# Three powers from one POOL instruction, weights scaled to 16-bit integers, and new orders on four engines

## Chip, core and metric

The kernel runs on one core of a Trainium2 chip. The metric is device time in microseconds (us) of one execution, the median over several; less is better. Five engines run their own instruction streams and meet at semaphores: PE (matmul), DVE (vector), ACT (activation), POOL (GpSimd) and SP, which here only issues DMAs.

## What is computed

16 samples of 128 rows by 256 columns go through a LoRA-adapted linear layer and a feed-forward block with quantized weights and activations; the input is added at the end.

```python
def bit_linear(x, w):                       # activation_quant: 8 bits by row; weight_quant: -1, 0, 1
    return einsum('bsh,oh->bso', activation_quant(x), weight_quant(w))
def weight_quant(w):
    scale = 1.0 / clip(mean(abs(w)), EPS, None)
    return clip(round(w * scale), -1.0, 1.0) / scale

y = x @ W.T + scalings[i] * (x @ A[i].T) @ Bm[i].T          # i: the sample's adapter
gate, up = bit_linear(y, w_gate), bit_linear(y, w_up)       # 256 -> 1024
a = up * square(relu(gate))
a = a * rsqrt(mean(square(a), -1) + LN_EPS) * subln_weight
return x + bit_linear(a, w_down)                            # 1024 -> 256
```

## The kernel before

One sample is one tile (128 partitions); 16 tiles go through a pipeline of single instructions. All orders are written out by hand: each engine's block calls its helpers in the order in which they run, with semaphore waits between.

**Weights (the first 20 us).** SP loads gate, up and down as six halves (`n` = 0, 1, 2 for the matrix, `h` for the half). Each half goes through three steps: the sum of magnitudes (`sum_abs`, ACT L346 or DVE L564), the scaling by the inverse mean with rounding to an int32 in place (`scale_weights`, ACT L350 or DVE L573), and a clip to -1, 0, 1 in bf16 (`clip`, POOL L238). PE adds a matrix's sums over the partitions (`total`), DVE makes mean and inverse (`mean`). Beside it DVE adds each adapter's product to `W` (`add_weights`, L561).

**A tile t.** PE projects into `y_ps` (L1020). DVE takes the row maximum (`largest_y`), the step and its inverse (`step_y`, `inverse_step_y`); `round_y` (ACT L368 or DVE) makes integers, `turn_q1` transposes them on PE, `keep_q1` (ACT L355 or DVE L585) copies them out. PE makes gate (L1032) and up (L1041). ACT does relu (L372) and its square (L360), DVE the product with up (`product`, L594). POOL multiplies by the norm's weight (`times_norm`, `prod_g`, L243). ACT sums squares (L375) over the product and one more column, the floor that carries EPS; this column is filled on DVE by `floor_column` (L554) from the cube of the inverse step (`inverse_cube`, L550). POOL takes the root by a power of 0.5 (`norm_root`, L248); DVE takes the maximum of `prod_g` (`largest_z`, L598), the step (`step_z`) and its inverse (L608), and the inverse norm (`inverse_norm`, L611) for the output's scale (`scale_out`, L614). `round_z` (POOL L252, for two tiles ACT L380) makes integers again, PE transposes them (L1072), `keep_q2` (ACT L364 or DVE L619) copies them out, PE multiplies by down (L1065), and `finish` on DVE (L626) scales, adds the input and lets SP store the tile.

**What sets the order.** POOL's run is `times_norm(t)`, `round_z(t-1)`, `norm_root(t)` for nearly every tile. Large tiles have two buffers, so `times_norm(t)` waits for `round_z(t-2)`. The last tile runs in two halves (L256, L630, L637, L644, L648).

Of the kernel before, what the change touches and what calls it, by code (L numbers as in the profile page):

```python
# [35 lines left out]
def adapter_ffn(nc, x, x_rest, adapter_of, first_in, second_in, gate_wt, up_wt, down_wt, norm_w, out):  # L36
# [15 lines left out]
    with ExitStack() as ctx:  # L52
# [15 lines left out]
        def part_of(parts, t):  # L68
# [150 lines left out]
        def _(pool):  # L219
# [7 lines left out]
            nc.gpsimd.memset(half[:], 0.5).then_inc(s_half, 1)  # L227

# [6 lines left out]

            def clip(n, h):
                dst = (gate_t[h][:], up_t[h][:], down_t[h][:].rearrange("p b o -> p (b o)"))[n]
                nc.gpsimd.tensor_scalar(dst, ffn_raw[n][h][:].bitcast(I32), 1.0, -1.0, ALU.min, ALU.max).then_inc(s_clip[n][h], 1)  # L238

            def times_norm(t):  # L240
                if t >= 2:
                    pool.wait_ge(s_zq, t - 1)
                nc.gpsimd.tensor_tensor(at(prod_g, t)[:], at(prod, t)[:, 0:I], g_all[:], ALU.mult).then_inc(s_pg, 1)  # L243
# [14 lines left out]

            pool.wait_ge(s_mul[0][1], 1)
            clip(0, 1)  # L260
            pool.wait_ge(s_mul[0][0], 1)
            clip(0, 0)
            pool.wait_ge(s_mul[1][0], 1)
            clip(1, 0)
            pool.wait_ge(s_mul[1][1], 1)
            clip(1, 1)
            pool.wait_ge(s_mul[2][0], 1)
            clip(2, 0)
            pool.wait_ge(s_prod, 1)
# [3 lines left out]
            pool.wait_ge(s_prod, 2)  # L273
            times_norm(1)
            norm_root(1)
            round_z(0)
            pool.wait_ge(s_mul[2][1], 1)
            clip(2, 1)
            pool.wait_ge(s_prod, 3)
# [3 lines left out]
            pool.wait_ge(s_prod, 4)  # L283
            times_norm(3)
            norm_root(3)
            round_z(2)
            norm_root(4)
            times_norm(4)
            round_z(3)
            times_norm(5)  # L290
            pool.wait_ge(s_zturn, 3)
            round_z(4)
            norm_root(5)
            pool.wait_ge(s_prod, 7)
            times_norm(6)
            pool.wait_ge(s_zturn, 4)
# [5 lines left out]
            pool.wait_ge(s_prod, 9)  # L302
            times_norm(8)
            round_z(7)
            norm_root(8)
            pool.wait_ge(s_prod, 10)
# [8 lines left out]
            round_z(10)  # L315
            pool.wait_ge(s_prod, 13)
# [3 lines left out]
            pool.wait_ge(s_prod, 14)  # L320
            times_norm(13)
            norm_root(13)
            pool.wait_ge(s_prod, 15)
# [4 lines left out]
            pool.wait_ge(s_zq, 14)  # L328
# [7 lines left out]
        def _(act):  # L336
# [12 lines left out]
            def scale_weights(n, h):  # L349
                nc.scalar.activation(ffn_raw[n][h][:].bitcast(I32), ffn_raw[n][h][:], ACT.Identity,  # L350
                                     scale=w_inv[:, n:n + 1]).then_inc(s_mul[n][h], 1)

            def keep_q1(t):
                act.wait_ge(s_qturn, t + 1)
                nc.scalar.activation(at(q1_t, t)[:].rearrange("p k t -> p (k t)"), q_ps, ACT.Identity,  # L355
                                     bias=-HALF_BIAS).then_inc(s_q1, 1)
# [47 lines left out]
            keep_xa(1)  # L404
            act.wait_ge(s_ffn[0][0], 16)
            sum_abs(0, 0)
            act.wait_ge(s_ffn[0][1], 16)
            sum_abs(0, 1)
            round_y(0)
            act.wait_ge(s_ffn[1][0], 16)  # L410
            sum_abs(1, 0)
            act.wait_ge(s_ffn[1][1], 16)
# [3 lines left out]
            keep_q1(0)  # L416
            act.wait_ge(s_winv, 2)
            scale_weights(1, 0)
            round_y(1)
            act.wait_ge(s_ffn[2][1], 16)  # L420
            sum_abs(2, 1)
            relu_gate(0)
            square_relu(0)
            round_y(2)
            relu_gate(1)
            keep_q1(2)
            square_relu(1)
            act.wait_ge(s_prod, 1)
            sum_squares(0)
            relu_gate(2)  # L430
            keep_q1(3)
            square_relu(2)
            round_y(4)
            sum_squares(1)
            scale_weights(2, 1)
            round_y(5)
            relu_gate(3)
            act.wait_ge(s_prod, 3)
            sum_squares(2)
            square_relu(3)  # L440
            round_y(6)
            relu_gate(4)
            keep_q1(5)
            square_relu(4)
            act.wait_ge(s_prod, 4)
            sum_squares(3)
            keep_q1(6)
            round_y(7)
            relu_gate(5)
            act.wait_ge(s_prod, 5)  # L450
            sum_squares(4)
            square_relu(5)
            round_y(8)
            keep_q1(7)
            relu_gate(6)
            keep_q2(1)
            square_relu(6)
            round_y(9)
            relu_gate(7)
            act.wait_ge(s_col, 6)  # L460
            sum_squares(5)
            square_relu(7)
            round_y(10)
            keep_q2(2)
            relu_gate(8)
            sum_squares(6)
            keep_q2(3)
            square_relu(8)
            act.wait_ge(s_col, 8)
            sum_squares(7)  # L470
            keep_q1(10)
            round_y(11)
            relu_gate(9)
            keep_q2(5)
            square_relu(9)
            act.wait_ge(s_prod, 9)
            sum_squares(8)
            round_y(12)
            relu_gate(10)
            keep_q1(11)  # L480
            square_relu(10)
            keep_q2(6)
            act.wait_ge(s_col, 10)
            sum_squares(9)
            relu_gate(11)
            round_y(13)
            square_relu(11)
            sum_squares(10)
            keep_q2(7)
            relu_gate(12)  # L490
            round_y(14)
            square_relu(12)
            act.wait_ge(s_col, 12)
            sum_squares(11)
            relu_gate(13)
            keep_q2(9)
            square_relu(13)
            keep_q1(14)
            act.wait_ge(s_prod, 13)
            sum_squares(12)  # L500
            keep_q2(10)
            round_y(15)
            relu_gate(14)
            keep_q1(15)
            square_relu(14)
            act.wait_ge(s_prod, 14)
            sum_squares(13)
            round_z(12)
            act.wait_ge(s_last['gate'][0], 1)
            relu_gate_half(0)  # L510
            act.wait_ge(s_prod, 15)
            sum_squares(14)
            act.wait_ge(s_last['relu'][0], 1)
            square_relu_half(0)
            keep_q2(12)
            act.wait_ge(s_last['gate'][1], 1)
            relu_gate_half(1)
            act.wait_ge(s_last['relu'][1], 1)
            square_relu_half(1)
            act.wait_ge(s_last['prod'][0], 1)  # L520
            sum_squares_half(0)
            act.wait_ge(s_zq, 14)
# [9 lines left out]
        def _(dve):  # L532
# [30 lines left out]
            def sum_abs(n, h):  # L563
                nc.vector.tensor_reduce(abs_sum[:, 2 * n + h:2 * n + h + 1], ffn_raw[n][h][:], AX.X, ALU.add,  # L564
                                        apply_absolute_value=True).then_inc(s_abs[n][h], 1)

# [5 lines left out]
            def scale_weights(n, h):  # L572
                nc.vector.tensor_scalar(ffn_raw[n][h][:].bitcast(I32), ffn_raw[n][h][:], w_inv[:, n:n + 1], None,  # L573
                                        ALU.mult).then_inc(s_mul[n][h], 1)

# [25 lines left out]
            def step_z(t):  # L601
                if t != LAST:
                    dve.wait_ge(s_zmax, t + 1)
# [3 lines left out]
            def inverse_step_z(t):  # L607
                nc.vector.reciprocal(at(z_scale, t)[:], at(z_step, t)[:]).then_inc(s_zscale, 1)  # L608
# [53 lines left out]
            add_weights(1)  # L662
            largest_y(0)
            step_y(0)
            inverse_step_y(0)
            add_weights(2)
            add_weights(3)
            dve.wait_ge(s_tot, 1)
            mean(0)
            add_weights(4)  # L670
            dve.wait_ge(s_winv, 1)
            scale_weights(0, 1)
            largest_y(1)
            add_weights(5)
# [3 lines left out]
            add_weights(6)  # L678
            inverse_cube(0)
            inverse_step_y(1)  # L680
            add_weights(7)
            dve.wait_ge(s_ffn[2][0], 16)
            sum_abs(2, 0)
            scale_weights(1, 1)
            dve.wait_ge(s_qturn, 2)
            keep_q1(1)
            largest_y(2)
            constants()
            step_y(2)
            inverse_step_y(2)  # L690
            dve.wait_ge(s_tot, 3)
            mean(2)
            floor_column(0)
            dve.wait_ge(s_winv, 3)
            scale_weights(2, 0)
            dve.wait_ge(s_up, 1)
            product(0)
            largest_y(3)
            step_y(3)
            inverse_cube(1)  # L700
            inverse_step_y(3)
            round_y(3)
            inverse_cube(2)
            floor_column(1)
# [3 lines left out]
            dve.wait_ge(s_sq, 1)  # L708
            dve.wait_ge(s_inv3, 3)
            floor_column(2)  # L710
            step_y(4)
            inverse_step_y(4)
            inverse_cube(3)
            largest_z(0)
            dve.wait_ge(s_yinv, 5)
            inverse_cube(4)
            dve.wait_ge(s_norm, 1)
            step_z(0)
            dve.wait_ge(s_zstep, 1)
            inverse_step_z(0)  # L720
            largest_y(5)
            inverse_norm(0)
            step_y(5)
            down_constant()
            inverse_step_y(5)
            product(2)
            dve.wait_ge(s_qturn, 5)
            keep_q1(4)
            largest_z(1)
            largest_y(6)  # L730
            dve.wait_ge(s_norm, 2)
            step_z(1)
            step_y(6)
            floor_column(3)
# [244 lines left out]
        def _(pe):  # L979
# [56 lines left out]
            def up(t):  # L1036
                if t >= 1:
                    pe.wait_ge(s_prod, t)
# [318 lines left out]
```

## Time and profile before

| | us |
|---|---|
| Median of 3 runs (lowest, highest) | 92.11 (92.01, 92.86) |
| The profiled execution, whole | 92.92 |
| Its span, first to last instruction | 90.2 |
| Busy in the span: PE, DVE, ACT, POOL | 79.0, 80.0, 78.3, 67.8 |
| Granted TensorE clock, mean | 0.999 of full speed |

The span is what the profile shows instruction by instruction; the whole execution has some 2.7 us around it. Busy shares are averages over stages, so the rows below go by stage. Ends of matmuls are modelled, and records of POOL are rough.

### The profile page before, as it was taken

What the parts mean: (1) busy time and instruction counts of PE and PEld (TensorE: products, weight loads), DVE (VectorE), ACT (ScalarE), POOL (GpSimd) and SP (SyncE); (2) the same over time, 40 slices, a digit from 0 to 9 for tenths busy, and PEclk for the clock granted to TensorE, in tenths of its full rate; (3) what the DMA queues carried; (4) which work ended last, traced back from release to release, by engine and by line L of the source; (5) the groups of instructions that cost most, each with busy time, mean ns of one, the idle gap of its engine ahead of it and who ended that gap; (6) DMA issues with size and microseconds to landing.
All of it is one profiled execution on the core that took longest, in us unless ns stands there. A gap on an engine that the chain in (4) does not pass through costs nothing.

```text
span 90.2 us, 1763 instructions
## 1 busy us (share of the span) xinstructions
PE 79.0 (88%) x556; PEld 53.6 (59%) x564; DVE 80.0 (89%) x237; ACT 78.3 (87%) x123; POOL 67.8 (75%) x64
## 2 busy tenths in 40 slices
PE   3999787999799999999999999999989987876660
PEld 3977565765265656648587667667756563455430
DVE  1038799999999999999999999999999999999960
ACT  4235999999999999999999999999999999999300
POOL 4100047549999998989999999999999998999000
PEclk9999999999999999999999999999999999999999
DMA  2999999999900000100011011001101101111111
GB/s 36 378 296 401 407 418 365 393 404 354 311 28 4 0 0 7 58 0 0 3 55 56 17 51 58 4 0 62 58 6 59 58 14 45 66 50 58 59 58 58
DMA packets 6138, 10.72 MB, mean 119 GB/s; under 512 B 498, under 2 KB 4594, under 8 KB 6002
## 3 DMA queue, kind: packets, MB, share of 16 engines
q1 hardware_dynamic: 6128, 10.62, 33.0%
q8 instruction: 4, 0.07, 0.3%
q14 instruction: 4, 0.03, 0.1%
q10 hardware_dynamic: 2, 0.00, 0.0%
HBM read 8.52 MB, written 2.10 MB: 118 GB/s over the span
## 4 chain that ended last, share of the span: by engine, by line
POOL 34%; DVE 21%; PE 19%; DMA 8%; issue 8%; ACT 6%; SPq 1%; DVEq 0%; POOLq 0%
POOL prod_g L243 19%; POOL z_q L252 11%; DMA gate_raw<-in_gate_wt 8%; PE y_ps L1020 5%; DVE prod L594 5%; DVE z_max L598 4%; PE gate_ps L1032 4%; PE up_ps L1041 4%; PE o_ps L1065 3%; POOL norm L248 2%; ACT up_near L346 2%; DVE o_sb L626 2%; DVE y_max L538 2%; PE z_ps L1072 2%; DVE prod L630 1%
## 5 line engine op out<-in xcount | busy, mean ns | idle before, releaser
L243 POOL TENSOR_TENSOR prod_g<-prod,g_all 128x1024 f32<-128x1024 f32 x15 | 35.5, 2364 | 0.8 <-ACT z_q L380 0.4
L594 DVE TENSOR_TENSOR prod<-square,up_ps 128x1024 f32<-128x1024 f32 x15 | 18.2, 1210 | 0.0
L598 DVE TENSOR_REDUCE z_max<-prod_g 128x1 f32<-128x1024 f32 x15 | 18.1, 1208 | 0.0
L1065 PE MATMUL o_ps<-down_t,q_t 128*128 128x256 bf16 x120 | 15.6, 273 | 1.2 <-DVE o_sb L626 0.7
L375 ACT ACTIVATE squares<-prod 128x1026 bf16<-128x1026 f32 x15 | 16.6, 1108 | 0.0
L360 ACT ACTIVATE square<-relu 128x1024 f32<-128x1024 f32 x15 | 16.5, 1102 | 0.0
L372 ACT ACTIVATE relu<-gate_ps 128x1024 f32<-128x1024 f32 x15 | 15.8, 1056 | 0.0
L1020 PE MATMUL y_ps<-w_eff,x_t 128*128 x56 | 15.4, 397 | 0.5 <-ACT y_q L368 0.5
L1041 PE MATMUL up_ps<-up_t,q_t 128*128 128x512 bf16 x57 | 14.8, 379 | 0.5 <-DVE prod L594 0.2
L1032 PE MATMUL gate_ps<-gate_t,q_t 128*128 128x512 bf16 x55 | 14.3, 379 | 0.8 <-POOL gate_t L238 0.6
L252 POOL TENSOR_SCALAR z_q<-prod_g,z_scale 128x1024 f32<-128x1024 f32 x13 | 14.5, 1116 | 0.5 <-DVE z_scale L608 0.5
L1065 PEld LDWEIGHTS o_ps<-down_t,q_t 128*128 128x128 bf16 x120 | 11.2, 98 | 4.4 <-issue 1.0
L1020 PEld LDWEIGHTS y_ps<-w_eff,x_t 128*128 128x128 f32 x56 | 9.6, 189 | 2.7 <-issue 1.7
L364 ACT ACTIVATE q_t<-z_ps 128x1024 bf16<-128x1024 f16 x10 | 10.8, 1075 | 0.2 <-PE z_ps L1072 0.2
L1072 PE MATMUL z_ps<-ident_h,z_q 128*128 128x128 f16 x120 | 9.2, 219 | 1.7 <-DVE q_t L619 1.3
L1072 PEld LDWEIGHTS z_ps<-ident_h,z_q 128*128 128x128 f16 x120 | 7.5, 98 | 4.0 <-ACT z_q L380 1.2
L1032 PEld LDWEIGHTS gate_ps<-gate_t,q_t 128*128 128x128 bf16 x60 | 5.5, 98 | 6.3 <-issue 0.9
L1041 PEld LDWEIGHTS up_ps<-up_t,q_t 128*128 128x128 bf16 x60 | 5.5, 98 | 5.9 <-DVE prod L594 0.8
L248 POOL TENSOR_TENSOR norm<-sum_sq,half 128x1 f32<-128x1 f32 x16 | 8.7, 544 | 0.2 <-DVE sum_sq L634 0.2
L238 POOL TENSOR_SCALAR gate_t<-gate_raw 128x1024 bf16<-128x1024 int32 x2 | 2.1, 1039 | 8.4 <-DVE gate_raw L573 8.2
L626 DVE SCALAR_TENSOR_TENSOR o_sb<-o_ps,o_scale,x_res 128x256 f32<-128x256 f32 x16 | 7.6, 474 | 0.8 <-DVE o_scale L614 0.8
L368 ACT ACTIVATE y_q<-y_ps,y_inv 128x256 f32<-128x256 f32 x15 | 7.5, 497 | 0.1
(104 smaller groups left out, 131.7 us busy)
## 6 DMA issues: line engine op xcount, KB each, us to landing
out<-o_sb SPq DMA_DIRECT2D x16, 128.0 KB, 1.7
x_res<-in_x SPq DMA_DIRECT2D x2, 768.0 KB, 15.9
gate_raw<-in_gate_wt SPq DMA_DIRECT2D x2, 512.0 KB, 6.5
up_raw<-in_up_wt SPq DMA_DIRECT2D x2, 512.0 KB, 8.0
down_raw<-in_down_wt SPq DMA_DIRECT2D x2, 512.0 KB, 9.5
x_t<-in_x_rest SPq DMA_DIRECT2D x1, 1024.0 KB, 14.8
second<-in_second SPq DMA_DIRECT2D x1, 512.0 KB, 3.9
g_all<-in_norm_w SPq DMA_DIRECT2D x1, 512.0 KB, 10.5
```

The costliest lines, as they stand in the source:

```text
L243: nc.gpsimd.tensor_tensor(at(prod_g, t)[:], at(prod, t)[:, 0:I], g_all[:], ALU.mult).then_inc(s_pg, 1)
L252: nc.gpsimd.tensor_scalar(at(z_q, t)[:], at(prod_g, t)[:], at(z_scale, t)[:], MAGIC_H, ALU.mult, ALU.add).then_inc(s_zq, 1)
L360: nc.scalar.activation(at(square, t)[:], at(relu, t)[:], ACT.Square).then_inc(s_square, 1)
L372: nc.scalar.activation(at(relu, t)[:], gate_ps[:], ACT.Relu).then_inc(s_relu, 1)
L375: nc.scalar.activation(at(squares, t)[:], at(prod, t)[:], ACT.Square, scale=SHRINK, accum_out=at(sum_sq, t)[:]).then_inc(s_sq, 1)
L594: nc.vector.tensor_tensor(at(prod, t)[:, 0:I], at(square, t)[:], up_ps[:], ALU.mult).then_inc(s_prod, 1)
L598: nc.vector.tensor_reduce(at(z_max, t)[:], at(prod_g, t)[:], AX.X, ALU.max, apply_absolute_value=True).then_inc(s_zmax, 1)
L1020: last = nc.tensor.matmul(y_ps, x_t[:, t - EARLY, k, :], w, start=(k == 0), stop=(k == KD - 1))
L1032: last = nc.tensor.matmul(gate_ps[:, cols(h)], at(q1_t, t)[:, k, :], gate_t[k][:, cols(h)], start=(k == 0), stop=(k == KD - 1))
L1041: last = nc.tensor.matmul(up_ps[:, cols(h)], at(q1_t, t)[:, k, :], up_t[k][:, cols(h)], start=(k == 0), stop=(k == KD - 1))
L1065: last = nc.tensor.matmul(o_ps, at(q2_t, t)[:, b * P:(b + 1) * P], down_t[b // (KI // 2)][:, b % (KI // 2), :], start=(b == 0), stop=(b == ...
L1072: last = nc.tensor.transpose(z_ps[:, b * P:(b + 1) * P], as_half[:, b * P:(b + 1) * P, 0], ident_h[:])
```

## The change

The small per-row tiles are laid together: `bases` holds the sum of squares of tile t beside the inverse step of tile t+2, `exponents` holds 0.5, -0.5, 3, 3, and one power instruction on POOL gives four columns: norm, inverse norm, and the cube of t+2's inverse step (twice). DVE's `inverse_norm` goes away, `inverse_cube` stays for tiles 0 and 1.

Scaled weights are rounded to int16 in the `ffn_near` tile instead of to int32 in place. Scaling goes to ACT for (0,0) and (2,0), to DVE for (1,0) and (2,1), to POOL for (0,1) and (1,1); clips go to DVE for (0,0), (1,1), (1,0) and to POOL for (0,1), (2,1), (2,0). ACT takes the sum of (2,0) from DVE.

The orders on POOL, ACT, DVE and PE are new; SP's is not. On POOL both clips of the down weight come ahead of the first `times_norm` (one was between tiles 1 and 2). ACT takes `round_z` for tiles 10, 13, 14 (before 12, 14). The last tile's second half of the square goes from ACT to POOL. `keep_q2` on ACT falls from 10 to 8, on DVE it rises from 5 to 7; `round_y` on DVE rises from 1 to 3.

```diff
+        exponents = sb("exponents", [P, 2, 2])
+        bases = ring("bases", 8, [P, 2])
+        powers = ring("powers", 8, [P, 2, 2])
+        sum_sq = [b[:, 0:1] for b in bases]
+        y_inv = [bases[(n - 2) % 8][:, 1:2] for n in range(8)]
+        norm = [p[:, 0, 0:1] for p in powers]
+        norm_inv = [p[:, 0, 1:2] for p in powers]
+        inv3 = [powers[(n - 2) % 8][:, 1, 0:1] for n in range(8)]
...
             def norm_root(t):
                 if t != LAST:
                     pool.wait_ge(s_sq, t + 1)
-                nc.gpsimd.tensor_tensor(at(norm, t)[:], at(sum_sq, t)[:], half[:], ALU.pow).then_inc(s_norm, 1)
+                count = 2 if t + 2 < TILES else 1
+                nc.gpsimd.tensor_tensor(at(powers, t)[:, 0:count, :],
+                                        at(bases, t)[:, 0:count].unsqueeze(2).to_broadcast([P, count, 2]),
+                                        exponents[:, 0:count, :], ALU.pow).then_inc(s_norm, 1)
...
+            def scale_weights(n, h):
+                nc.gpsimd.tensor_scalar(ffn_near[n][h][:].bitcast(I16), ffn_raw[n][h][:], w_inv[:, n:n + 1], 1.0, ALU.mult,
+                                        ALU.mult).then_inc(s_mul[n][h], 1)
...
+            pool.wait_ge(s_winv, 1)
+            scale_weights(0, 1)
             pool.wait_ge(s_mul[0][1], 1)
             clip(0, 1)
...
+            pool.wait_ge(s_winv, 2)
+            scale_weights(1, 1)
+            pool.wait_ge(s_mul[2][1], 1)
+            clip(2, 1)
             pool.wait_ge(s_mul[2][0], 1)
             clip(2, 0)
...
             norm_root(14)
-            round_z(13)
+            square_relu_half(1)
+            pool.wait_ge(s_zq, 14)
             pool.wait_ge(s_last['prod'][0], 1)
...
+            def clip(n, h):
+                dst = (gate_t[h][:], up_t[h][:], down_t[h][:].rearrange("p b o -> p (b o)"))[n]
+                nc.vector.tensor_scalar(dst, ffn_near[n][h][:].bitcast(I16), 1.0, -1.0, ALU.min, ALU.max).then_inc(s_clip[n][h], 1)
...
-            def inverse_norm(t):
-                nc.vector.reciprocal(at(norm_inv, t)[:], at(norm, t)[:]).then_inc(s_ninv, 1)
```

## Rows read from the trace of the kernel before

**Rows 1.** Page: busy time and share of each engine; chain's share by engine.
```profile
PE 79.0 (88%) x556; PEld 53.6 (59%) x564; DVE 80.0 (89%) x237; ACT 78.3 (87%) x123; POOL 67.8 (75%) x64
...
POOL 34%; DVE 21%; PE 19%; DMA 8%; issue 8%; ACT 6%; SPq 1%; DVEq 0%; POOLq 0%
```

**Rows 2.** Windows: window, its length, busy us per engine, clock, DMA share, GB/s.
```profile
40.00:72.00 32.00, 31.44 (x240) 21.82 (x242) 32.00 (x98) 32.00 (x49) 31.77 (x24) 1.00 0.10 34
72.00:90.20 18.20, 11.79 (x101) 7.55 (x100) 15.10 (x42) 12.07 (x20) 10.78 (x10) 1.00 0.15 50
```

**Rows 3.** Timeline of POOL: start, us, operation, count, idle time before it and its releaser.
```profile
20.71 2.37 POOL L243 TENSOR_TENSOR prod_g<-prod,g_all 128x1024 f32<-128x1024 f32 x1 [0.17 <-DVE prod L594]
...
27.52 1.03 POOL L238 TENSOR_SCALAR down_t<-down_raw 128x1024 bf16<-128x1024 int32 x1
...
76.12 2.38 POOL L243 TENSOR_TENSOR prod_g<-prod,g_all 128x1024 f32<-128x1024 f32 x1 [0.40 <-ACT z_q L380]
...
78.98 1.13 POOL L252 TENSOR_SCALAR z_q<-prod_g,z_scale 128x1024 f32<-128x1024 f32 x1
80.27 2.51 POOL L256 TENSOR_TENSOR prod_g<-prod,g_all 128x512 f32<-128x512 f32 x2
82.94 0.55 POOL L248 TENSOR_TENSOR norm<-sum_sq,half 128x1 f32<-128x1 f32 x1 [0.16 <-DVE sum_sq L634]
```

**Rows 4.** Lines: group of instructions | busy us, mean ns | idle before, releasers.
```profile
L243 POOL TENSOR_TENSOR prod_g<-prod,g_all 128x1024 f32<-128x1024 f32 x15 | 35.5, 2364 | 0.8 <-ACT z_q L380 0.4 <-DVE prod L594 0.2
...
L252 POOL TENSOR_SCALAR z_q<-prod_g,z_scale 128x1024 f32<-128x1024 f32 x13 | 14.5, 1116 | 0.5 <-DVE z_scale L608 0.5
...
L248 POOL TENSOR_TENSOR norm<-sum_sq,half 128x1 f32<-128x1 f32 x16 | 8.7, 544 | 0.2 <-DVE sum_sq L634 0.2
...
L368 ACT ACTIVATE y_q<-y_ps,y_inv 128x256 f32<-128x256 f32 x15 | 7.5, 497 | 0.1
...
L550 DVE TENSOR_SCALAR inv<-y_inv 128x1 f32<-128x1 f32 x16 | 4.2, 263 | 0.0
L355 ACT ACTIVATE q_t<-q_ps 128x256 bf16<-128x256 f16 x10 | 4.2, 416 | 0.0
...
L611 DVE RECIPROCAL norm_inv<-norm 128x1 f32<-128x1 f32 x16 | 2.4, 150 | 0.0
...
L350 ACT ACTIVATE down_raw<-down_raw,w_inv 128x1024 int32<-128x1024 f32 x1 | 1.1, 1139 | 0.0
```

**Rows 5.** Timeline of all engines, the first 20 us.
```profile
6.08 0.37 ACT L342 ACTIVATE xa_sb<-z_ps,s_own 128x128 f32<-128x128 f32 x1 [0.30 <-PE z_ps L988]
...
11.58 1.06 ACT L346 ACTIVATE up_near<-up_raw 128x1024 bf16<-128x1024 f32 x1
...
12.54 0.19 ACT L346 ACTIVATION_READ_ACCUMULATOR up_near<-up_raw 128x1 f32 x1
...
16.37 1.02 ACT L372 ACTIVATE relu<-gate_ps 128x1024 f32<-128x1024 f32 x1
...
17.42 1.06 ACT L360 ACTIVATE square<-relu 128x1024 f32<-128x1024 f32 x1
...
19.41 1.22 DVE L594 TENSOR_TENSOR prod<-square,up_ps 128x1024 f32<-128x1024 f32 x1
```

**Rows 6.** Chain of waits in order of time: start, us on the chain, what.
```profile
71.27 1.11 POOL z_q L252
...
83.44 0.47 DVE o_sb L626
...
84.15 0.21 DVE z_step L604
84.36 0.07 DVE norm_inv L611
...
84.56 0.19 DVE o_scale L614
...
84.78 0.36 DVE z_q L644
```

More of the change, by code:

```diff
@@ L227, in _ @@
             nc.gpsimd.memset(half[:], 0.5).then_inc(s_half, 1)
+            for part, exponent in ((exponents[:, 0, 0:1], 0.5), (exponents[:, 0, 1:2], -0.5), (exponents[:, 1, :], 3.0)):
+                nc.gpsimd.memset(part, exponent)
             pool.wait_ge(s_first, 16)
@@ L415, in _ @@
             scale_weights(0, 0)
[L416 to L419, printed above, removed]
+            act.wait_ge(s_ffn[2][0], 16)
+            sum_abs(2, 0)
             act.wait_ge(s_ffn[2][1], 16)
@@ L677, in _ @@
             step_y(1)
-            add_weights(6)
-            inverse_cube(0)
+            dve.wait_ge(s_mul[0][0], 1)
+            clip(0, 0)
             inverse_step_y(1)
             add_weights(7)
[L682 to L686, printed above, removed]
+            round_y(1)
+            scale_weights(1, 0)
+            dve.wait_ge(s_mul[1][1], 1)
+            clip(1, 1)
+            dve.wait_ge(s_mul[1][0], 1)
+            clip(1, 0)
             largest_y(2)
-            constants()
             step_y(2)
-            inverse_step_y(2)
             dve.wait_ge(s_tot, 3)
             mean(2)
-            floor_column(0)
+            inverse_step_y(2)
             dve.wait_ge(s_winv, 3)
-            scale_weights(2, 0)
+            scale_weights(2, 1)
             dve.wait_ge(s_up, 1)
             product(0)
+            constants()
+            dve.wait_ge(s_qturn, 3)
+            keep_q1(2)
             largest_y(3)
             step_y(3)
+            floor_column(0)
+            inverse_step_y(3)
+            down_constant()
+            round_y(3)
             inverse_cube(1)
[L701 to L704, printed above, removed]
             dve.wait_ge(s_up, 2)
@@ L756, in _ @@
-            inverse_step_z(2)
+            largest_z(3)
+            keep_q2(1)
             largest_y(8)
-            inverse_cube(6)
+            dve.wait_ge(s_zmax, 4)
+            dve.wait_ge(s_norm, 4)
+            step_z(3)
             step_y(8)
-            finish(0)
+            floor_column(5)
+            inverse_step_z(3)
             inverse_step_y(8)
-            inverse_norm(2)
-            largest_z(3)
             dve.wait_ge(s_up, 6)
             product(5)
+            dve.wait_ge(s_o, 2)
@@ L780, in _ @@
             step_z(4)
             floor_column(6)
-            dve.wait_ge(s_zstep, 5)
+            step_y(9)
+            scale_out(2)
             inverse_step_z(4)
+            inverse_step_y(9)
             dve.wait_ge(s_up, 7)
+            keep_q1(8)
             product(6)
+            largest_z(5)
             largest_y(10)
-            scale_out(4)
-            step_y(10)
-            dve.wait_ge(s_qturn, 9)
-            keep_q1(8)
-            inverse_step_y(10)
-            finish(1)
@@ L793, in _ @@
-            largest_z(5)
-            inverse_cube(7)
-            dve.wait_ge(s_norm, 6)
-            inverse_norm(5)
-            step_z(5)
+            finish(2)
+            step_y(10)
+            scale_out(3)
+            dve.wait_ge(s_norm, 6)
+            step_z(5)
+            inverse_step_y(10)
+            scale_out(4)
+            inverse_step_z(5)
             dve.wait_ge(s_up, 8)
             product(7)
+            floor_column(7)
+            dve.wait_ge(s_o, 4)
+            finish(3)
@@ L800, in _ @@
+            largest_z(6)
             largest_y(11)
-            dve.wait_ge(s_zstep, 6)
-            inverse_step_z(5)
-            floor_column(7)
-            keep_q1(9)
+            dve.wait_ge(s_norm, 7)
+            floor_column(8)
+            dve.wait_ge(s_zmax, 7)
+            step_z(6)
             step_y(11)
-            scale_out(5)
-            inverse_cube(8)
-            dve.wait_ge(s_o, 3)
-            finish(2)
-            largest_z(6)
-            dve.wait_ge(s_norm, 7)
-            inverse_norm(6)
@@ L949, in _ @@
             largest_z_half(1)
-            dve.wait_ge(s_o, 14)
-            finish(13)
             dve.wait_ge(s_last['zmax'][1], 1)
@@ L1145, in _ @@
             project(5)
+            pe.wait_ge(s_q1, 4)
+            turn_q1(4)
             gate(3)
             adapter_of_tile[6] = load_adapter(6)
-            turn_q1(4)
-            stay_warm(z_bank, 3)
             pe.wait_ge(s_yq, 6)
             project(6)
-            pe.wait_ge(s_relu, 4)
-            pe.wait_ge(s_q1, 5)
-            gate(4)
+            pe.wait_ge(s_prod, 3)
             up(3)
-            turn_q1(5)
             pe.wait_ge(s_zq, 1)
             turn_q2(0)
+            pe.wait_ge(s_q1, 5)
+            turn_q1(5)
+            gate(4)
+            pe.wait_ge(s_q2, 1)
+            down(0)
             adapter_of_tile[7] = load_adapter(7)
@@ L1161, in _ @@
             project(7)
+            pe.wait_ge(s_relu, 5)
+            gate(5)
+            pe.wait_ge(s_prod, 4)
             up(4)
-            pe.wait_ge(s_q1, 6)
-            gate(5)
+            pe.wait_ge(s_zq, 2)
+            turn_q2(1)
+            adapter_of_tile[8] = load_adapter(8)
             turn_q1(6)
-            pe.wait_ge(s_clip[2][1], 1)
-            pe.wait_ge(s_q2, 1)
-            down(0)
-            adapter_of_tile[8] = load_adapter(8)
             pe.wait_ge(s_yq, 8)
             project(8)
+            pe.wait_ge(s_q1, 7)
+            gate(6)
+            pe.wait_ge(s_prod, 5)
             up(5)
             turn_q1(7)
-            pe.wait_ge(s_relu, 6)
-            gate(6)
-            pe.wait_ge(s_zq, 2)
-            turn_q2(1)
+            pe.wait_ge(s_zq, 3)
+            pe.wait_ge(s_q2, 2)
+            turn_q2(2)
+            down(1)
             adapter_of_tile[9] = load_adapter(9)
@@ L1203, in _ @@
             down(2)
+            adapter_of_tile[10] = load_adapter(10)
+            pe.wait_ge(s_yq, 10)
+            project(10)
+            pe.wait_ge(s_prod, 7)
+            up(7)
+            turn_q1(9)
+            pe.wait_ge(s_relu, 8)
+            gate(8)
+            pe.wait_ge(s_q2, 4)
+            pe.wait_ge(s_fin, 3)
+            down(3)
+            adapter_of_tile[11] = load_adapter(11)
+            pe.wait_ge(s_yq, 11)
+            project(11)
+            turn_q2(4)
+            pe.wait_ge(s_prod, 8)
             up(8)
@@ L1258, in _ @@
             turn_q2(9)
+            gate(13)
             pe.wait_ge(s_fin, 8)
```

472 lines of the change are left out of this document (202 added, 270 removed).

## The prediction

> **What bounds the kernel now.** The page comes first: four engines are busy for 75 to 89% of the span, so no single share names the limit [rows 1]. The windows show why: from 40 to 72 us DVE and ACT are busy all the time and POOL for 31.77 of 32.00 us; in the last 18 us POOL has 10.78, ACT 12.07, DVE 15.10 [rows 2]. POOL's share is the lowest of the four only because it has little to do in the first 20 us. The reader should look next at its timeline: the first `prod_g` starts at 20.71, the last power instruction ends at 82.94 + 0.55 = 83.49 [rows 3], 62.8 us later. By the lines view its work there is 15 x 2.364 (`prod_g`) + 2.51 (two halves) + 13 x 1.116 (`z_q`) + 16 x 0.544 (`norm`) + 1.03 (one clip) = 62.2 us [rows 3, 4]. POOL is full from the first tile to the last; the tiles come every 2.36 + 1.11 + 0.54, about 4.0 us. The chain of waits agrees: POOL has 34% of it, more than any other engine [rows 1], and leaves it only at 71.27 + 1.11; the end is DVE's small steps, transposes and matmuls [rows 6]. ACT and DVE are full too, but what ends the kernel is: when POOL starts on tile 0, how much it then has to do, and what lies behind its last power.
>
> So I sum four terms: POOL's start, POOL's work up to `prod_g` of tile 14, the power instruction, the tail. The profiled execution took 92.92 us for a span of 90.2; the median of the runs shown is 92.11, so 0.8 lower. The sum is made as a difference against the profiled one and then set against 92.11.
>
> **DVE's relief.** DVE loses 16 inverse norms (0.150 each) and 14 of 16 cubes (0.263 each): 2.4 + 3.7 = 6.1 us [rows 4]. It also loses one sum of a weight half, and takes three clips, two more `q2` copies and two more roundings of y net. As POOL is full, this is worth nothing by itself. It pays only where POOL waited for DVE or ACT, or where DVE's steps are the chain (the tail).
>
> **Start of POOL's main run: +1.0.** Before, `prod_g` of tile 0 waits for the product, which starts at 19.41 [rows 5]. After, POOL must first clip both halves of the down weight, and the first half's scaling is on ACT behind other work. ACT's sum of the second up half ends at 12.54 + 0.19 = 12.73 [rows 5]; `keep_xa(1)`, now between two sums instead of ahead of them, adds between nothing and its 0.37 [rows 5], as the second sum had to wait a little for its load; I take 0.25, so 12.98. Then come in the new order: scaling (0,0) 1.14, two sums of 1.06 + 0.19 each, relu 1.02, `keep_q1(1)` 0.42, square 1.06, rounding of y 0.50, scaling (2,0) 1.14 [rows 4, 5]. That is 20.8; POOL's clip adds 1.03 [rows 3] and `prod_g` starts at 21.8, 1.1 later than 20.71. POOL's two scalings are not on this path: a `tensor_scalar` with a per-partition scalar takes 1.116 at 1024 columns in fp32, a clip 1.03 [rows 3, 4]; and I take these for the 16-bit forms too. Gate's inverse mean is there by 12.98 at the latest, when ACT scales by it, so POOL's scaling and clip of gate end by 15.2, ahead of ACT's relu at 16.6 by more than the 0.9 of a gate matmul, and those of up by some 17.5, well ahead of 20.8. Without that cover their 4.3 us would show. The clips on DVE are bounded above by the 1.03 of POOL and below by nothing; three of them replace a sum and a scaling there and end before the square, which sets the product. The three new memsets lie in the time in which POOL waits for the first load: nothing. I take +1.0, with 0.5 to 1.5 as bounds, since a step of the new order may wait on PE or a load where I summed back to back.
>
> **POOL's work from `prod_g` 0 to `prod_g` 14: -1.5.** Before, 76.12 - 20.71 = 55.41 us [rows 3]. In it lie 14 `prod_g`, 12 `z_q`, 14 powers and one clip. After, 14, 12 (tiles 0 to 9, 11, 12; tile 10 goes to ACT, and 13 comes no longer behind) and 14, and no clip, which is now ahead: -1.03. In the stretch POOL also waited, by the idle column of the lines 0.8 for `prod_g` and 0.5 for `z_q`, less the 0.17 ahead of tile 0 [rows 3, 4]. The 6 us that DVE loses should remove part of that. Against it `prod_g` 12 must now wait for ACT's `z_q` 10, which stands behind the sum of squares 11. Bounds: all 1.1 gone, or 1.1 more lost; I take half gone, -0.5.
>
> **The power instruction: +0.1.** Now one power on 128x1 takes 0.544 [rows 4]; it becomes one on 128x2x2 (x1x2 in the last two tiles), 14 times ahead of `prod_g` 14. No row has a power of more than one column. Below: it cannot be cheaper than the one column, so 0.544. Above: a two-operand instruction without power takes 2.364 for 1024 and 1.25 for 512 columns [rows 3, 4], so 2.2 ns a column on about 0.14 fixed; the 0.40 that the power adds would be paid for each of four columns: 0.14 + 4 x 0.40 = 1.74, 1.2 more, 17 us in all. The row it is nearest to is the power's own, of which it differs by three columns. I take those at the 2.2 ns that a further column costs in the only rows with a slope: 0.55, so 14 x 0.007 = 0.1 us. That is the weakest term. Every 0.1 us of a dearer instruction is 1.4 us of the kernel, since nothing covers POOL.
>
> The power also feeds new readers: the floor column of tile t+2 takes the cube from tile t's power. Tile t's power ends before `prod_g` of t+1 starts, and the sum of squares that needs the column is a tile later: some 4 us of slack, nothing lost.
>
> **The tail: -0.6.** Before, `prod_g` 14 is followed by a power 0.55, `z_q` 13 1.13, and the two halves 2.51 [rows 3]. After, `z_q` 13 is on ACT and half a square of 512 columns in its place, two operands, 1.25 by the half `prod_g`: +0.1. Behind the last power the chain has `finish(13)` 0.47, an inverse norm 0.07 and an output scale 0.19 between the last power and the first half's rounding at 84.78 [rows 6]. All three are elsewhere now: -0.7. Bounds: -0.9 if the 0.16 wait ahead of the last power goes too, 0 if ACT, which now has `q2` 13 and `z_q` 13 and 14 there, delivers the last sum of squares 0.6 late.
>
> **Sum.** +1.0 - 1.0 - 0.5 + 0.1 - 0.6 = -1.0 us: 91.9 against the profiled 92.92, and 91.1 against the median 92.11. About 1% is what a measurement of this kernel can tell from no change, so faster means below 91.2, slower above 93.0. The forecast's own range is 90.0 to 92.0.
>
> **Rivals.**
>
> 1. The power pays by column (the side slower than before). Place: each of the 14 instructions on the full POOL. At the upper bound the time is 91.0 + 17 = 108; at half, 99. It passes 92.11 when the instruction is 0.08 us above 0.544, and decides, at 93.0, from 0.14 us above: a power of 0.68. For it: 0.40 of the 0.544 belongs to the power itself, which is much for one column. Against it: the rows with many columns show that POOL overlaps columns, 2.2 ns each against 140 ns to start. The Trainium skill (GPSIMD Engine Reference, section "Elementwise — side-by-side cycle accounting") says that a loop body of three or more operations an element is limited by issue slots, some three operations a cycle, so that a longer body costs more for every column; no row here shows it for the power, and by that rule the time is this rival's.
>
> 2. The relief goes nowhere. POOL stays as long as before, as the later start (bound +1.5) and new waits (`prod_g` 12 for ACT's `z_q`, the last sum of squares behind two roundings) eat the clip and the tail: +1.5 - 1.0 + 0.1 + 0.5 - 0.6 = +0.5, 92.6; between 91.2 and 93.0. For it: POOL, DVE and ACT are all full between 40 and 72 us, so a shift of any order makes some wait. Against it: DVE has 6 us less to do.
>
> 3. All waits of POOL go and the start is at its lower bound: +0.5 - 1.0 - 1.1 + 0.1 - 0.9 = -2.4, 89.7. For it: the order has room on DVE everywhere. Against it: ACT too was full between 40 and 72 us [rows 2], and one more `z_q` goes to it.
>
> **Chances.** Forecast 0.53, of it 0.43 below 91.2 and 0.10 between there and 92.0; rival 1 0.27, all of it slower, 0.14 above 95; rival 2 0.15; rival 3 0.05. So faster 0.43 + 0.05 = 0.48, within 1% 0.10 + 0.15 = 0.25, slower 0.27. The range 90.0 to 95.0 leaves out 0.19: it reaches over rival 2 and a power of up to 0.83.
>
> **What would show it.** The mean of the power's row is decisive: 0.55 to 0.6 for the forecast, 0.68 or more for rival 1. The start of the first `prod_g` should be at 21.2 to 22.2; the distance from there to `prod_g` 14 about 54.0; `prod_g` 12 should start without a wait of over 0.5 us for ACT's `z_q`; from `prod_g` 14 to the first half's rounding 8.1 instead of 84.78 - 76.12 = 8.66. DVE should be busy for some 5 us less and show gaps between 40 and 72 us. I am wrong if the power's price is, if POOL waits in the middle, or if PE, whose waits I left out, becomes what POOL waits for.

## The result and the profile after

The changed kernel takes 95.45 us (95.07 to 95.57), the kernel before 92.16 in the same comparison: a ratio of 1.033, 95% interval 1.028 to 1.038. It is slower by 3.3 us, where 1.0 less was forecast. The profiled span is 93.3 us against 90.2.

The page's busy line and the chain by engine, to be read beside [rows 1]:

```profile
PE 80.8 (87%) x564; PEld 53.3 (57%) x564; DVE 79.0 (85%) x211; ACT 77.8 (83%) x121; POOL 73.6 (79%) x66
...
POOL 63%; issue 12%; DVE 11%; PE 10%; POOLq 0%; DVEq 0%
```

The windows, as in [rows 2] (the last one is longer by 3.1 us):

```profile
40.00:72.00 32.00, 30.66 (x219) 19.42 (x217) 28.97 (x77) 29.68 (x45) 32.00 (x23) 1.00 0.09 30
72.00:93.30 21.30, 13.02 (x112) 8.59 (x110) 17.19 (x44) 14.24 (x23) 14.96 (x12) 1.00 0.15 50
```

POOL has 5.8 us more, DVE and ACT have 1.0 and 0.5 less and show gaps in the middle, and POOL makes 63% of the chain instead of 34%. POOL's timeline, beside [rows 3]:

```profile
18.19 2.05 POOL L251 TENSOR_SCALAR down_t<-down_near 128x1024 bf16<-128x1024 int16 x2 [3.25 <-DVE down_near L581]
20.20 2.38 POOL L261 TENSOR_TENSOR prod_g<-prod,g_all 128x1024 f32<-128x1024 f32 x1
...
49.02 1.03 POOL L267 TENSOR_TENSOR powers<-bases,exponents 128x4 f32<-128x4 f32 x1
50.00 2.38 POOL L261 TENSOR_TENSOR prod_g<-prod,g_all 128x1024 f32<-128x1024 f32 x1
...
79.71 2.42 POOL L261 TENSOR_TENSOR prod_g<-prod,g_all 128x1024 f32<-128x1024 f32 x1
82.03 0.76 POOL L267 TENSOR_TENSOR powers<-bases,exponents 128x2 f32<-128x2 f32 x1
82.69 1.10 POOL L254 TENSOR_TENSOR square<-relu 128x512 f32<-128x512 f32 x1
83.69 2.57 POOL L277 TENSOR_TENSOR prod_g<-prod,g_all 128x512 f32<-128x512 f32 x2
86.34 0.70 POOL L267 TENSOR_TENSOR powers<-bases,exponents 128x2 f32<-128x2 f32 x1
```

And the groups of POOL by line and form, beside [rows 4]:

```profile
L261 POOL TENSOR_TENSOR prod_g<-prod,g_all 128x1024 f32<-128x1024 f32 x15 | 35.9, 2395 | 0.0
...
L267 POOL TENSOR_TENSOR powers<-bases,exponents 128x4 f32<-128x4 f32 x14 | 14.5, 1039 | 0.0
L273 POOL TENSOR_SCALAR z_q<-prod_g,z_scale 128x1024 f32<-128x1024 f32 x12 | 13.8, 1149 | 0.0
...
L267 POOL TENSOR_TENSOR powers<-bases,exponents 128x2 f32<-128x2 f32 x2 | 1.5, 728 | 0.1
```

The power of four columns takes 1.039 us in place of 0.544. From the start of a power to the start of the next `prod_g` it is now 50.00 - 49.02 = 0.98, where it was 56.90 - 56.38 = 0.52 before:

```profile
56.38 0.54 POOL L248 TENSOR_TENSOR norm<-sum_sq,half 128x1 f32<-128x1 f32 x1
56.90 2.36 POOL L243 TENSOR_TENSOR prod_g<-prod,g_all 128x1024 f32<-128x1024 f32 x1
```

So POOL has 0.46 more 14 times: 6.4 us. It never waits between tiles: the idle columns are 0.0.

By the sum's own terms, in these rows: the first `prod_g` starts at 20.20 (before 20.71: -0.5); from there to `prod_g` 14 it is 79.71 - 20.20 = 59.51 (before 55.41: +4.1); the rest of the span is 93.3 - 79.71 = 13.6 (before 90.2 - 76.12 = 14.1: -0.5). Together +3.1, the difference of the spans.

The tail in the chain of waits, beside [rows 6]:

```profile
87.34 0.23 DVE z_step L614
...
87.58 0.17 DVE z_scale L619
...
87.78 0.50 DVE z_q L652
```

The step's end, the inverse and the rounding follow each other with nothing between; from `prod_g` 14 to the rounding it is 87.78 - 79.71 = 8.07 (before 8.66).

### The profile page after: what moved, and what is told of

The parts are those of the page before. It is cut to its first block, busy times and chain, and to the rows that moved or that the text cites. A ratio compares the mean times of both kernels' runs of the same rounds, so it can differ in the third digit from the quotient of the medians.

```text
span 93.3 us, 1741 instructions
## 1 busy us (share of the span) xinstructions
PE 80.8 (87%) x564; PEld 53.3 (57%) x564; DVE 79.0 (85%) x211; ACT 77.8 (83%) x121; POOL 73.6 (79%) x66
## 4 chain that ended last, share of the span: by engine, by line
POOL 63%; issue 12%; DVE 11%; PE 10%; POOLq 0%; DVEq 0%
POOL prod_g L261 33%; POOL powers L267 16%; POOL z_q L273 9%; DVE w_eff L573 5%; PE z_ps L956 4%; POOL prod_g L277 3%; DVE y_max L550 1%; POOL down_t L251 1%; PE gate_ps L1004 1%; POOL square L254 1%; PE up_ps L967 1%; PE y_ps L992 1%; PE q_ps L960 1%; DVE down_near L581 1%; DVE max_half L645 1%
## 5 line engine op out<-in xcount | busy, mean ns | idle before, releaser
L267 POOL TENSOR_TENSOR powers<-bases,exponents 128x4 f32<-128x4 f32 (+1 forms) x16 | 16.0, 1000 | 0.1
L367 ACT ACTIVATE square<-relu 128x1024 f32<-128x1024 f32 x15 | 16.0, 1067 | 0.0
L382 ACT ACTIVATE squares<-prod 128x1026 bf16<-128x1026 f32 x15 | 16.0, 1067 | 0.0
L1004 PE MATMUL gate_ps<-gate_t,q_t 128*128 128x512 bf16 x60 | 15.4, 379 | 0.4 <-DVE gate_t L586 0.3
L1011 PE MATMUL up_ps<-up_t,q_t 128*128 128x512 bf16 x60 | 15.4, 379 | 0.0
L273 POOL TENSOR_SCALAR z_q<-prod_g,z_scale 128x1024 f32<-128x1024 f32 x12 | 13.8, 1149 | 0.0
L371 ACT ACTIVATE q_t<-z_ps 128x1024 bf16<-128x1024 f16 x8 | 8.2, 1030 | 0.5 <-PE z_ps L1042 0.3
L375 ACT ACTIVATE y_q<-y_ps,bases 128x256 f32<-128x256 f32 x13 | 6.2, 477 | 2.9 <-DVE bases L559 2.9
L550 DVE TENSOR_REDUCE y_max<-y_ps 128x1 f32<-128x256 f32 x16 | 6.6, 415 | 0.2
```

The costliest lines, as they stand in the source:

```text
L267: nc.gpsimd.tensor_tensor(at(powers, t)[:, 0:count, :], at(bases, t)[:, 0:count].unsqueeze(2).to_broadcast([P, count, 2]), exponents[:, 0: ...
L273: nc.gpsimd.tensor_scalar(at(z_q, t)[:], at(prod_g, t)[:], at(z_scale, t)[:], MAGIC_H, ALU.mult, ALU.add).then_inc(s_zq, 1)
L367: nc.scalar.activation(at(square, t)[:], at(relu, t)[:], ACT.Square).then_inc(s_square, 1)
L382: nc.scalar.activation(at(squares, t)[:], at(prod, t)[:], ACT.Square, scale=SHRINK, accum_out=at(sum_sq, t)[:]).then_inc(s_sq, 1)
L1004: last = nc.tensor.matmul(gate_ps[:, cols(h)], at(q1_t, t)[:, k, :], gate_t[k][:, cols(h)], start=(k == 0), stop=(k == KD - 1))
L1011: last = nc.tensor.matmul(up_ps[:, cols(h)], at(q1_t, t)[:, k, :], up_t[k][:, cols(h)], start=(k == 0), stop=(k == KD - 1))
```

## Experiments

Theory: the power pays by column, and the other steps of the change bring about what was forecast. Rivals: the new orders are slower by themselves; the price of the power finds cover; POOL is not the only engine that ends the kernel. Each ratio is to the kernel before in the same comparison, since its median moved between 92.2 and 92.9 us.

**The price by columns.** Six powers in POOL's idle start of the kernel before.

```diff
+            nc.gpsimd.tensor_tensor(try_out[:, 0:1], try_in[:, 0:1], try_exp[:, 0:1], ALU.pow)
+            nc.gpsimd.tensor_tensor(try_out[:, 1:3], try_in[:, 1:3], try_exp[:, 1:3], ALU.pow)
...
             pool.wait_ge(s_mul[0][1], 1)
             clip(0, 1)
```

> The kernel before with six more powers on POOL while it waits for the first weights: 1, 2, 3, 4, 8 and 16 columns in one row, unread. Theory (a constant price by column): 0.54, 0.71, 0.87, 1.04, 1.7 and 3.0 us, so 0.165 us a column on 0.38. Rival (the price comes with the two rows of the access pattern, or in blocks of columns): 4, 8 and 16 columns cost no more than some 0.8 us. The time of the kernel stays within 0.5 us of the kernel before.

POOL's timeline of this run:

```profile
4.40 0.55 POOL L263 TENSOR_TENSOR try_out<-try_in,try_exp 128x1 f32<-128x1 f32 x1
4.92 0.71 POOL L264 TENSOR_TENSOR try_out<-try_in,try_exp 128x2 f32<-128x2 f32 x1
5.59 0.90 POOL L265 TENSOR_TENSOR try_out<-try_in,try_exp 128x3 f32<-128x3 f32 x1
6.46 1.01 POOL L266 TENSOR_TENSOR try_out<-try_in,try_exp 128x4 f32<-128x4 f32 x1
7.43 1.64 POOL L267 TENSOR_TENSOR try_out<-try_in,try_exp 128x8 f32<-128x8 f32 x1
9.04 2.90 POOL L268 TENSOR_TENSOR try_out<-try_in,try_exp 128x16 f32<-128x16 f32 x1
```

0.55, 0.71, 0.90, 1.01, 1.64, 2.90: (2.90 - 0.55) / 15 = 0.157 us a column on 0.40, straight from 1 to 16. There are no blocks, and the broadcast and the two rows of the change's form matter little: it takes 1.04 where four columns in one row take 1.01. The kernel took 92.84 us in one execution.

**The price alone, in the kernel before.**

```diff
-                nc.gpsimd.tensor_tensor(at(norm, t)[:], at(sum_sq, t)[:], half[:], ALU.pow).then_inc(s_norm, 1)
+                nc.gpsimd.tensor_tensor(at(powers, t)[:], at(sum_sq, t)[:].unsqueeze(2).to_broadcast([P, 2, 2]), halves[:], ALU.pow).then_inc(s_norm, 1)
```

> The kernel before with nothing changed but the power's shape: it writes four equal columns of which one is read, and DVE still makes inverse norm and cube. Theory (columns): POOL is full in this kernel too, so 15 powers ahead of the tail cost 0.50 each and the time is 92.2 + 7.4 = 99.6, between 98.5 and 100.5. Rival (orders): the waits of the new orders cost the time and the dearer power finds cover here; 92 to 95 us.

98.77 us, ratio 1.067 (1.060 to 1.075): +6.2 us; the profiled span is 96.1 us against 90.2. The rival's cover is not there. All four exponents are 0.5 here and the power takes 1.01 us, so the change's other exponents are not what makes it dear. Its window from 40 to 72 us:

```profile
40.00:72.00 32.00, 29.23 (x218) 19.43 (x217) 29.10 (x86) 29.12 (x43) 31.92 (x22) 1.00 0.09 30
```

POOL stays full at 31.92, DVE and ACT fall to 29.1.

**The price with DVE's relief, in the orders before.** `inverse_norm` and 14 cubes go, the floor column of tile t+2 stands behind `step_z(t)`, and ACT's sum of squares waits for that column.

```diff
-            inverse_cube(4)
...
             step_z(0)
+            floor_column(2)
...
-            inverse_norm(0)
```

> The orders and weights of the kernel before with the whole power part of the change: four columns, DVE without inverse norms and without the cubes of tiles 2 to 15, the floor column of tile t+2 right behind the step of tile t. Theory (POOL is full, DVE's relief is worth nothing by itself): as the version before with four unread columns, 98.1 to 99.3 us. Rival (DVE was a limit as well): 6 us less on DVE give back part, 95.5 to 97.5 us.

98.11 us, ratio 1.065 (1.054 to 1.075), within its interval the same as without the relief. DVE in the window falls from 29.10 to 27.83, and nobody uses it:

```profile
40.00:72.00 32.00, 28.88 (x215) 19.60 (x218) 27.83 (x73) 29.51 (x43) 31.92 (x22) 1.00 0.09 30
```

So the whole power part in the old orders costs 6.5%. The changed kernel stands at 1.033: its orders and weight steps, which were not tried apart, give back 3% of it.

**The change with the price that the prediction gave the power.** This kernel leaves out the inverse norm and the cube and reads constants in their place, so DVE keeps its relief.

```diff
-                count = 2 if t + 2 < TILES else 1
...
+                nc.gpsimd.tensor_tensor(at(norm, t), at(sum_sq, t), half[:], ALU.pow).then_inc(s_norm, 1)
```

> The changed kernel with DVE relieved as in the change, but the power on POOL gives the one column norm; inverse norm and cube are left out (constants set at the start stand in for them). This is the price that the prediction gave to the power, 0.55 us, with everything else of the change in place. Theory (the power's price is the step that failed, the others hold): POOL has 14 x 0.46 us less than in the changed kernel, and the time is 1.0 us below the kernel before, a ratio of 0.983 to 0.995. Rival (the new orders are no better even so): a ratio of 1.00 or more.

91.54 us, ratio 0.989 (0.982 to 0.995); the forecast's was 91.1 / 92.11 = 0.989. So the dear power costs the changed kernel 1.033 - 0.989 = 4.4%, 4.1 us: more than the whole loss of 3.3. The stretch on POOL:

```profile
20.54 2.37 POOL L263 TENSOR_TENSOR prod_g<-prod,g_all 128x1024 f32<-128x1024 f32 x1
...
74.90 2.36 POOL L263 TENSOR_TENSOR prod_g<-prod,g_all 128x1024 f32<-128x1024 f32 x1
```

74.90 - 20.54 = 54.4 us where 54.0 was forecast. But the chain of this kernel is no longer POOL's:

```profile
DVE 69%; PE 15%; issue 10%; POOL 2%; ACT 1%; POOLq 0%; DVEq 0%
```

Its window, with DVE at 31.86, ACT at 32.00 and POOL at 31.46:

```profile
40.00:72.00 32.00, 31.66 (x241) 21.50 (x239) 31.86 (x86) 32.00 (x51) 31.46 (x24) 1.00 0.10 34
```

**The change with DVE paying for inverse norm and cube.** One column on POOL; DVE makes both, first just ahead of the reader:

```diff
             def floor_column(t):
+                if t >= 2:
+                    inverse_cube(t)
+                    dve.wait_ge(s_inv3, t + 1)
...
             def scale_out(t):
+                nc.vector.reciprocal(at(norm_inv, t), at(norm, t)).then_inc(s_ninv, 1)
+                dve.wait_ge(s_ninv, t + 1)
```

> The changed kernel with all its new orders and its integer weights, but the power on POOL gives one column as before; DVE makes the inverse norm just ahead of each output scale and the cube just ahead of each floor column. Theory (columns): in the changed kernel the power took 1.04 us instead of 0.54 on a POOL that never pauses, so 14 x 0.50 + 2 x 0.18 = 7.3 us go from POOL; DVE takes back 6 us and may become the limit, so 88 to 91.5 us, faster than before. Rival (orders): the new orders and waits make the kernel slower by themselves and POOL only shows it; then it stays above 93 us.

Slower than anything else in these orders: ratio 1.049 (1.040 to 1.057). Both theories missed: it is above 93, but not for the orders alone. So the same work again, each instruction one place behind its source and far ahead of its reader:

```diff
             step_z(4)
             floor_column(6)
+            inverse_norm(4)
             step_y(9)
             scale_out(2)
             inverse_step_z(4)
             inverse_step_y(9)
             dve.wait_ge(s_up, 7)
             keep_q1(8)
+            dve.wait_ge(s_yinv, 10)
+            inverse_cube(9)
```

> Again the changed kernel with a one-column power and DVE making inverse norm and cube, but each of these now stands one instruction behind the step that feeds it and well ahead of its reader, so no wait falls between the two. Theory (DVE's work): in the new orders DVE has taken over two more copies of q2 and two more roundings of y, and with 6 us back it is the limit; 95.5 to 97.5 us, about the 97.5 of the version with the waits. Rival (waits): DVE stalled on its own fresh results there, 30 times some 0.1 us; then 92 to 94 us.

93.86 us, ratio 1.013 (1.008 to 1.018): the waits cost 1.049 - 1.013 = 3.6%, 3.3 us. Here the rival of that run holds, and DVE's timelines show the price pair by pair. First an inverse norm of the run with the waits, its reader right behind it, then one of this run, with another instruction behind it:

```profile
47.15 0.15 DVE L622 RECIPROCAL powers<-powers 128x1 f32<-128x1 f32 x1
47.34 0.27 DVE L624 TENSOR_SCALAR o_scale<-z_step,powers,down_c 128x1 f32<-128x1 f32 x1
```

```profile
50.59 0.15 DVE L621 RECIPROCAL powers<-powers 128x1 f32<-128x1 f32 x1
50.66 0.67 DVE L630 TENSOR_SCALAR q_t<-z_ps 128x1024 bf16<-128x1024 f16 x1
```

The reader starts 0.19 us behind the start of its source, another instruction 0.07 behind it. For the cube it is 0.30 against 0.18. So a pair costs 0.12 us, and the 29 that were taken apart (the last inverse norm still has its reader behind it) 3.5 us.

What is left against the run with the same power and no such work, 1.013 against 0.989, is the price of DVE's own part: 2.4%, 2.3 us. Counted from start to start that part is 16 x 0.07 + 14 x 0.18 = 3.6 us and not the 6.1 of its records, as neighbours overlap. With all the work of the kernel before, the new orders and weight steps, as placed here, are so 1.3% slower than the old: the first rival is right to that extent, and the gain to 0.989 comes from DVE's relief.

The window, and a wait of POOL by the waits view (us in total, times, longest):

```profile
40.00:72.00 32.00, 31.32 (x222) 20.66 (x227) 32.00 (x99) 31.48 (x47) 30.13 (x23) 1.00 0.09 30
```

```profile
POOL z_q L270 <- DVE z_scale L618: 3.4, 6, 1.2
```

DVE is full at 32.00 and POOL waits for its inverse step.

**Two columns on POOL, the cube on DVE.** Two runs, the first with the cube just ahead of its reader, the second with it placed as above:

> The changed kernel, but the power gives two columns, norm and inverse norm; DVE makes the cube just ahead of each floor column. Theory (columns): the two-column power took 0.73 us in the changed kernel, so POOL has 14 x 0.31 = 4.4 us less and the time is 95.4 - 4.4 = 91.0, between 90.3 and 91.8. Rival (orders): above 94 us.

> The changed kernel with a two-column power; DVE makes the cube, one instruction behind the inverse step and well ahead of the floor column. Theory (DVE's work): DVE has 3.7 us more than in the changed kernel and was the chain in the version with the waits, so 94 us again. Rival (waits): 91.5 to 93 us, the best of this family.

```diff
+                nc.gpsimd.tensor_tensor(at(powers, t)[:, 0:1, :], at(bases, t)[:, 0:1].unsqueeze(2).to_broadcast([P, 1, 2]),
+                                        exponents[:, 0:1, :], ALU.pow).then_inc(s_norm, 1)
```

Ratios 1.020 (1.010 to 1.030) and 1.015 (1.004 to 1.026): 94.25 and 94.08 us, closer to "DVE's work" than to a gain from the placing. The 14 pairs that were taken apart are 0.30 and 0.18 us long here too, 1.7 us of DVE's time, but the times differ by 0.4% only and their intervals overlap, so this pair of runs does not show what the waits are worth. The first run's forecast of 91.0 from POOL's saving alone missed by 3 us, as DVE took over the chain.

**What POOL's time is worth in the kernel before.** Two runs take work from POOL there: the power, replaced by a memset, and the clip in the middle of its run, which goes to DVE.

```diff
-                nc.gpsimd.tensor_tensor(at(norm, t)[:], at(sum_sq, t)[:], half[:], ALU.pow).then_inc(s_norm, 1)
+                nc.gpsimd.memset(at(norm, t)[:], 0.5).then_inc(s_norm, 1)
```

> The kernel before with the power left out: a memset of one column takes its place, so the norm is a constant. Nothing else changes, so POOL alone has 0.4 us a tile less. Theory (POOL alone ends the kernel): 14 x 0.42 = 5.9 us less, about 86.5 us, a ratio of 0.93 to 0.95. Rival (DVE and ACT are just as full, so that POOL can only lose time and not gain it): 1 to 2 us less, a ratio of 0.975 to 0.99.

91.99 us, ratio 0.996 (0.992 to 0.999). Of the 5.9 us that POOL lost in its stretch only 0.4 came through, less than even the rival of that run had. The chain, the window and POOL's main wait:

```profile
DVE 48%; PE 26%; DMA 8%; ACT 6%; issue 6%; SPq 1%; POOL 1%; DVEq 0%
```

```profile
40.00:72.00 32.00, 31.74 (x243) 21.78 (x242) 32.00 (x102) 32.00 (x50) 28.89 (x24) 1.00 0.10 34
```

```profile
POOL z_q L252 <- DVE z_scale L608: 4.3, 7, 1.5
```

DVE and ACT are full at 32.00 as before; POOL has 28.89 and waits for DVE.

```diff
-            pool.wait_ge(s_mul[2][1], 1)
-            clip(2, 1)
...
             product(2)
+            dve.wait_ge(s_mul[2][1], 1)
+            clip(2, 1)
```

> The kernel before with one weight step of the change alone: the last half of down is scaled to int16 and its clip goes from the middle of POOL's run to DVE, behind the product of tile 2. POOL has 1.03 us less in its run, DVE about 0.45 us more (the 16-bit clip on DVE took 0.41 to 0.50 in the changed kernel). Theory (POOL alone ends the kernel): 1.0 us less, a ratio of 0.985 to 0.993. Rival (DVE and ACT are as full): no gain or up to 0.5 us more, 0.995 to 1.006.

92.88 us, ratio 1.004 (1.000 to 1.008): no gain. POOL's groups in this run show what became of the 1.03 us:

```profile
L244 POOL TENSOR_TENSOR prod_g<-prod,g_all 128x1024 f32<-128x1024 f32 x15 | 35.7, 2381 | 1.2 <-DVE prod L598 0.6 <-ACT z_q L380 0.4
L253 POOL TENSOR_SCALAR z_q<-prod_g,z_scale 128x1024 f32<-128x1024 f32 x13 | 14.6, 1124 | 1.3 <-DVE z_scale L612 1.3
```

1.2 + 1.3 us idle in place of 0.8 + 0.5 [rows 4].

No version of these beats the kernel before with the whole computation in it: one, two and four columns in the new orders stand at 1.013, 1.015 and 1.033.

## Why the prediction failed, step by step

**The power (+0.1 forecast, +6.4 on POOL): the step that failed.** The prediction took three more columns at the 2.2 ns of a multiplication's column, by the row "it is nearest to". They cost 157 ns each. The mechanism was rival 1's, which pays by column; its upper bound of 0.40 a column was too high by a factor of 2.5. The bound gave all of 0.544 - 0.14 to the column, but of the 0.55 only 0.157 goes with the column and some 0.40 is paid once for the instruction. Rival 1's rule, a power of 0.68 or more is slower by over 1%, would have sorted the case: it was 1.04. The Trainium skill (GPSIMD Engine Reference, "Elementwise — side-by-side cycle accounting") has a loop body of three or more operations an element limited by issue slots, at roughly three operations a cycle, so a longer body costs more for every column. The trace agrees in direction, 157 ns against 2.2; how many operations the power's body has, no run here shows. The shown rows could not give the slope; a chance of 0.27 for rival 1 was too low for a term with such ends.

**That nothing covers POOL ("every 0.1 us is 1.4 us"): nearly right upward in the old orders, too strong in the new.** The price alone cost 6.2 us in the old orders, nearly all of 15 x 0.46 = 6.9. In the changed kernel 4.1 us of it came through. Its stretch of 59.5 us stands against 54.4 with the cheap power: 5.1 more and not 6.4, as some 1.1 us of waits in that cheaper run went too.

**"What ends the kernel" is POOL: too strong.** It was the chain, but not alone. Downward the limit is shared: 5.9 us off POOL brought 0.4 (0.996), and 1.03 off it with a little on DVE brought nothing. I read a chain through POOL as if it priced both directions, though DVE and ACT stood at 32.00 in the same window [rows 2], and though the chain left POOL at 72.38 [rows 6], 11 us ahead of the end of POOL's last power. With the cheap power the chain was DVE's, so that this run met the forecast's 0.989 is luck in part: in its spans the start came at -0.2 us (20.54 against 20.71), the stretch at -1.0 and the rest at -0.3 (88.7 - 74.90 against 90.2 - 76.12), where +1.0, -1.4 and -0.6 were forecast.

**DVE's relief is worth nothing by itself: right where POOL is dear, wrong where it isn't.** With four columns in the old orders 1.065 against 1.067; with one column in the new orders 2.3 us. Its size was wrong as well: the 6.1 us of records are 3.6 of DVE's time, and DVE is busy 79.0 us where it was 80.0, 1.0 less instead of the 5 that were to show it; with the cheap power it has 78.1.

**The start (+1.0 forecast): too dear.** It came at 20.20 instead of 21.8. The path that I summed was not the last to end, either: ACT's scaling of (2,0) ended at 17.77 + 1.14 = 18.91, but POOL had waited 3.25 us for DVE's scaling of (2,1) until 18.19 and then made both clips, 2.05 us, one behind the other. ACT's timeline shows two reasons for the earlier start:

```profile
6.92 1.06 ACT L354 ACTIVATE gate_near<-gate_raw 128x1024 bf16<-128x1024 f32 x1 [0.79 <-DMA gate_raw<-in_gate_wt]
...
11.94 1.13 ACT L358 ACTIVATE gate_near<-gate_raw,w_inv 128x1024 int16<-128x1024 f32 x1
12.98 1.04 ACT L354 ACTIVATE down_near<-down_raw 128x1024 bf16<-128x1024 f32 x1
...
14.02 1.04 ACT L354 ACTIVATE down_near<-down_raw 128x1024 bf16<-128x1024 f32 x1
...
17.77 1.14 ACT L358 ACTIVATE down_near<-down_raw,w_inv 128x1024 int16<-128x1024 f32 x1
```

The first sum starts at 6.92 instead of the 7.76 of before, because the load landed earlier; in the other profiled runs of this case it starts between 7.28 and 8.35, whatever the order. Counted from that sum, the first `prod_g` is 13.28 behind it, against 12.95 in the old order: +0.33. The other five runs in the new orders lie at 13.09 to 13.24, four others in the old ones at 12.93 to 13.08, and the one with six more powers at 13.21. The rest of my 1.0 is that I added durations: the sum of the down half starts at 12.98 and the next at 14.02, 1.04 apart, where I counted 1.06 + 0.19. ACT's neighbours overlap by some 0.1 us each, and I summed ten of them.

**POOL's stretch without the power (-1.5 forecast).** The run with the cheap power has 54.4, before 55.41: -1.0, the clip. The half of the waits that I struck out is about as long there as before, 1.1 us, now for DVE's inverse step; in the changed kernel, where POOL is late itself, they are gone. `prod_g` 12 did not wait for ACT's `z_q` 10.

**The tail (-0.6 forecast): right in size, in part by luck.** It is 8.07 against 8.66, though the two powers in it cost 0.36 more, which the term left out; half a square on POOL took 1.10 instead of 1.25, and from the end of the last power to the rounding it is 87.78 - 87.04 = 0.74 against 84.78 - 83.49 = 1.29, so 0.55 less instead of 0.7.

**Weights as 16-bit integers: no price was seen, as forecast.** POOL's clips are the 1.04 of before, its scalings 1.12 and 1.28 and off the path; DVE's clips take 0.41 to 0.50.

The sum would have been right with the right price only in sign: 91.0 + 14 x 0.49 = 97.9, measured 95.45; the stretch paid less than the full price, as POOL's waits went, and the start was cheaper.

## What to carry to other kernels

An instruction that costs much at one column has an unknown slope, and the slope of another operation does not stand in for it: measure it in an idle stretch of the same kernel before moving work into it. Where several engines are full at once, the one on the chain prices an added microsecond but not a removed one; moving work between two full engines is worth the difference only, and here 6.4 us on POOL replaced 3.6 on DVE. Where records overlap, what a small instruction costs is read from start to start and not from its record. A result that DVE needs from itself belongs one instruction behind its source and well ahead of its reader: 29 pairs with a wait between them cost this kernel 3.3 us.

## What was not expected of the hardware

The power on POOL is linear from 1 to 16 columns, 157 ns each, 70 times a multiplication's column. The first sum of the weights moves with its load's landing, by up to 1.4 us between profiled runs of equal loads (first sum at 6.92 to 8.35), which is more than a 1% step. POOL's second scaling took 1.27 to 1.28 us in all six profiled runs of the new orders, where its first took 1.12. DVE's clip of gate ran beside it each time and took 0.42 to 0.50 us, in four of the six no more than the other two clips; what makes the scaling dearer was not tried.
